# Gated linear attention and a ternary feed-forward layer on eight cores: both parts in one program, weight loads and a first layer moved into the last chunks

### What is the reference?

```python
def reference(x, W_q, W_k, W_v, Wg_K, bg_K, Wg_C, bg_C, W_o, W1, b1, W2, b2):   # x: (8, 4096, 1024), H = 16, DK = DV = 64
    xn = _layernorm(x, axis=-1)
    # attention part
        aK = jax.nn.sigmoid(proj(Wg_K, DK, bg_K) / TAU)
        aC = jax.nn.sigmoid(proj(Wg_C, DK, bg_C) / TAU)
        def step(carry, inp):
            S_K, C_QV, G = carry
            q_t, k_t, v_t, aK_t, aC_t = inp
            gate_outer = aK_t[..., :, None] * aK_t[..., None, :]
            S_K_gated = gate_outer * S_K
            C_QV_prev = aC_t[..., None] * C_QV
            k_t_C = jnp.einsum('bhk,bhkv->bhv', k_t, C_QV_prev)
            G = aK_t[..., None] * G + k_t[..., :, None] * k_t_C[..., None, :]
            S_K = S_K_gated + k_t[..., :, None] * k_t[..., None, :]
            C_QV = C_QV_prev + q_t[..., :, None] * v_t[..., None, :]
            S_C = jnp.einsum('bhij,bhjv->bhiv', S_K, C_QV)
            o_t = jnp.einsum('bhk,bhkv->bhv', q_t, S_C - G)
            return ((S_K, C_QV, G), o_t)
        return out @ W_o
    # feed-forward part, both weights made ternary
        def _ternary(w):
            scale = jnp.maximum(jnp.mean(jnp.abs(w)), 1e-08)
            w_t = jnp.clip(jnp.round(w / scale), -1.0, 1.0)
            return w + jax.lax.stop_gradient(w_t - w)
        h = jax.nn.gelu(xn @ _ternary(W1).T + b1, approximate=False)
        out = h @ _ternary(W2).T + b2
    return x + attention(xn) + feed_forward(xn)
```

### Which lines change?

- One block holds both parts; each engine runs its `_a` function and then its `_b` function. The tensors of the second part lie over those of the first, the ternary weights in pieces (`W1T` in two halves, `W2T` in three) over tiles that come free one after another.
- SyncE issues the 16 W1 loads (half slices) in chunks 29 and 30, 19 of the 32 W2 loads behind them, and the other 13 when the last state steps are done.
- The second part starts with the last tile, whose input is still in `xn_fm`. Its first layer is now pieces (`f1`) in the gaps of the last two chunks, evicted by a Gelu from `pD` to `h_fm[0]`. From then on the order is first layer of the next tile, second layer of this one, with two buffers of h.
- In step d the products with the identity that carried the old states into PSUM are gone. VectorE adds the old state to the new sum (`sumst`) and then scales it: five operations for three.
- At the start only tile 0's input is normalized and turned; chunks 2 and 3 are turned by transfers in chunk 0. The loads of x for them wait for `wk`.
- The gap order is changed a little, `out_sb` has one buffer, and GpSimd's `spread` runs on its waits alone.

```diff
@@ -32,19 +32,27 @@
     wo = [("wo", c - 1, 0), ("wo", c - 1, 1)]
     q = [("q", i, u) for u in range(4)]
     k = [("k", i, u) for u in range(4)]
-    with_gc = [gc[0], cum[0][0], gc[1]]
     if c % 2 == 0:
-        gaps = [gk, with_gc, [v[0], cum[0][1]], [v[1], cum[1][0]], [wo[0], cum[1][1], wo[1]] + col,
-                q[0:2], q[2:3], q[3:4]]
+        gaps = [gk, gc + cum[0][0:1], [v[0], cum[0][1]], [v[1], cum[1][0]], wo + cum[1][1:2],
+                q[0:2] + col, q[2:3], q[3:4]]
     else:
-        gaps = [k[0:2], k[2:4], gk, with_gc, [v[0], cum[0][1]], [cum[1][0], v[1], cum[1][1]],
-                wo[0:1] + col, wo[1:2]]
+        gaps = [k[0:2], k[2:4], gk, [gc[0], cum[0][0], gc[1], cum[0][1]], [v[0], cum[1][0]],
+                [v[1], cum[1][1]], wo[0:1] + col, wo[1:2]]
     def there(u):
         if u[0] in ("q", "k"):
             return u[1] < CH // 2
         return 0 <= u[1] < CH
+    def ffn(a, b):
+        return [("f1", f) for f in range(a, b)]
+    if c == CH - 2:
+        return [[u for u in g if there(u)] for g in gaps[:5]] + [ffn(0, 3) + col, ffn(3, 6), ffn(6, 9)]
+    if c == CH - 1:
+        return [ffn(9, 13), ffn(13, 17), ffn(17, 21), ffn(21, 25), ffn(25, 29), ffn(29, 32),
+                wo[0:1], wo[1:2]]
     return [[u for u in g if there(u)] for g in gaps]
...
@@ -52,7 +60,6 @@
     out = [("tp", cc, h) for cc in range(2) for h in range(2)]
     out += [("g", 0, 0, 0), ("g", 0, 0, 1), ("cum", 0, 0, 0), ("cum", 0, 0, 1)]
     out += [("g", 0, 1, 0), ("g", 0, 1, 1), ("cum", 0, 1, 0), ("cum", 0, 1, 1)]
-    out += [("tp", cc, h) for cc in range(2, 4) for h in range(2)]
     out += [("q", 0, u) for u in range(4)] + [("k", 0, u) for u in range(4)]
     return out + [("v", 0, 0), ("v", 0, 1), ("col", 0)]
...
+def first_ln(c, CH):
+    if c == 0:
+        return 2
+    return c + 3 if c % 2 == 1 and c + 3 < CH else None
...
@@ -221,6 +237,40 @@
             rowst = sbA("rowst", [32, 128], F32)
             colst = sbA("colst", [128, 32], F32)
+        with contextlib.ExitStack() as ctxB:
+            sbB = lambda name, shape, dt: ctxB.enter_context(nc.sbuf_tensor(name, shape, dt))
+            W1T = [sbB("W1T%d" % i, [128, 8 * 2048], BF16) for i in range(2)]
+            W2Ta = sbB("W2Ta", [128, 16 * D], BF16)
+            h0 = sbB("h_fm0", [128, 32 * 256], BF16)
+            W2Tb = sbB("W2Tb", [128, 11 * D], BF16)
+            W2Tc = sbB("W2Tc", [128, 5 * D], BF16)
+            h_fm = [h0, sbB("h_fm1", [128, 32 * 256], BF16)]
+            xB = sbB("xB_sb", [128, 4 * D], F32)
+            yp_sb = sbB("yp_sb", [128, 2 * D], BF16)
+            b2_bc = sbB("b2_bc", [128, D], F32)
+            outB = sbB("outB_sb", [128, 2 * D], F32)
+            f1_banks = [pU[0], pU[1], pB[0], pB[1]]
+            f2_banks = [pT, pS, pD[0], pD[1]]
+            def w2_piece(f, at, n):
+                t, b = (W2Ta, f) if f < 16 else (W2Tb, f - 16) if f < 27 else (W2Tc, f - 27)
+                return t[:, D * b + at:D * b + at + n]
+            def w1_piece(f, k):
+                at = 2048 * k + 128 * (f % 16)
+                return W1T[f // 16][:, at:at + 128]
+            def load_w2(e, f):
+                e.dma_start(w2_piece(f, 0, D), dw2s[:, 128 * f:128 * (f + 1)],
+                            transpose=True).then_inc(q_w2t, 16)
+            def chunk_at(m):
+                return 2 * (NT - 1 - m // 2) + m % 2
             def half(t, q, p):
                 return t[64 * q:64 * (q + 1), 128 * p:128 * (p + 1)]
...
@@ -307,18 +357,40 @@
                     e.dma_start(wstage[0][at:at + 1, :], dbgk.ap()[None, :]).then_inc(q_bg, 16)
                     e.dma_start(wstage[0][at + 1:at + 2, :], dbgc.ap()[None, :]).then_inc(q_bg, 16)
                 e.dma_start(b1_st[:, :], db1.ap().rearrange("(c p) -> c p", p=128)).then_inc(q_b1, 16)
-                for cc in range(4):
-                    load_x(cc + 2)
+                e.wait_ge(q_w["wk"], 16)
+                load_x(2)
+                load_x(3)
+                turn_kp(0)
+                turn_z(0)
                 e.wait_ge(s_lo, 1)
                 load_w(0)
                 load_w(1)
-                turn_kp(0)
-                turn_z(0)
                 store_xn(0)
-                store_xn(1)
                 left = None
+                def load_w1(half, k):
+                    if k == 0:
+                        e.wait_ge(q_scr[0], 16 * 16)
+                        e.wait_ge(q_scr[1], 16 * 16)
+                        e.wait_ge(s_dense, dense.at[(("k", NT - 1, 3), ("g", CH - 1, 1, 1))[half]] + 1)
+                    e.dma_start(W1T[half][:, 2048 * k:2048 * (k + 1)],
+                                dw1s[2048 * half:2048 * (half + 1), 128 * k:128 * (k + 1)],
+                                transpose=True).then_inc(q_w1t[half], 16)
                 for c in range(CH):
+                    ln = first_ln(c, CH)
                     for s in range(8):
+                        if ln is not None and s in (1, 3):
+                            turn_xn(ln + s // 2)
+                            if ln + 2 + s // 2 < CH:
+                                load_x(ln + 2 + s // 2)
+                        if c == 0 and s == 5:
+                            store_xn(1)
+                        if c == CH - 3 and s >= 2:
+                            load_w1(0, s - 2)
+                        elif c == CH - 2 and s < 2:
+                            load_w1(0, s + 6)
+                        elif c == CH - 2:
+                            load_w1(1, s - 2)
                         if c % 2 == 0:
                             if s == 3 and c + 1 < CH:
                                 turn_kp(c + 1)
@@ -328,13 +400,9 @@
                             if s == 6 and c > 0:
                                 store_yp(c - 1)
                         else:
-                            if s in (1, 3) and c + 3 + s // 2 < CH:
-                                turn_xn(c + 3 + s // 2)
-                                if c + 5 + s // 2 < CH:
-                                    load_x(c + 5 + s // 2)
                             if s == 5 and c + 1 < CH:
                                 turn_kp(c + 1)
-                                if c + 4 < CH:
+                                if (c + 3) // 2 < NT - 2:
                                     store_xn((c + 3) // 2)
                             if s == 6 and c + 1 < CH:
                                 turn_z(c + 1)
@@ -342,10 +410,78 @@
                             if left is not None:
                                 after_tern(left)
                             left = tern_at[(c, s)]
+                        if c == CH - 2 and s == 0:
+                            after_tern(left)
+                        if c == CH - 2 and s == 7:
+                            load_w1(1, 6)
+                            load_w1(1, 7)
+                            e.wait_ge(q_scr[0], 16 * 32)
+                            e.wait_ge(q_scr[1], 16 * 32)
+                            e.wait_ge(s_dense, dense.at[("v", CH - 1, 1)] + 1)
+                            for f in range(8):
+                                load_w2(e, f)
+                            e.wait_ge(s_Kn, CH)
+                            e.wait_ge(s_X, CH)
+                            e.wait_ge(s_sp[1], CH)
+                            e.wait_ge(s_dense, dense.at[("cum", CH - 1, 1, 1)] + 1)
+                            e.wait_ge(q_xn[0], 16 * (NT - 1))
+                            e.wait_ge(q_xn[1], 16 * (NT - 1))
+                            for f in range(16, 27):
+                                load_w2(e, f)
                     if c % 2 == 1:
                         store_yp(c - 1)
-                after_tern(left)
                 store_yp(CH - 1)
+            def sync_b(e):
+                def load_xn(p):
+                    t = NT - 1 - p
+                    if p == 2:
+                        e.wait_ge(s_dense, dense.at[("f1", 31)] + 1)
+                    else:
+                        e.wait_ge(s_f1, 32 * (p - 2))
+                    e.wait_ge(q_xs[t % 2], 16 * (NT // 2 - 1))
+                    e.dma_start(xn_fm[t % 2][:, :],
+                                dxn[128 * t:128 * (t + 1), :]).then_inc(q_xnl[t % 2], 16)
+                def load_xb(m):
+                    if m >= 4:
+                        e.wait_ge(s_y, 2 * (m - 4) + 2)
+                    e.dma_start(xB[:, (m % 4) * D:(m % 4 + 1) * D],
+                                dx[L * chunk_at(m):L * (chunk_at(m) + 1), :]).then_inc(q_xb[m % 4], 16)
+                def load_yp(m):
+                    if m >= 2:
+                        e.wait_ge(s_half, m - 1)
+                    e.dma_start(yp_sb[:, (m % 2) * D:(m % 2 + 1) * D],
+                                dyp[L * chunk_at(m):L * (chunk_at(m) + 1), :]).then_inc(q_ypl[m % 2], 16)
+                e.wait_ge(s_ST, NG)
+                for f in range(27, 32):
+                    load_w2(e, f)
+                e.wait_ge(s_st, NG)
```

(185 more changed lines are left out.)

178 lines of the change are left out of this document (41 added, 137 removed).

### Where does the old version spend its time?

The page is one execution under the profiler, slowest core; times in us unless marked ns, Lnnn a source line. Parts: engine busy times, 40 slices in busy tenths (PEclk is TensorE's granted clock), DMA queues, the critical chain, the costliest instruction groups (busy, mean ns, idle before and its releaser), DMA issues.

```text
span 2127.3 us, 46194 instructions; the slowest of 8 cores (2113.8 to 2127.3 us)
## 1 busy us (share of the span) xinstructions
PE 1930.6 (91%) x18368; PEld 1248.2 (59%) x18368; DVE 754.6 (35%) x1307; ACT 888.8 (42%) x1676; POOL 46.2 (2%) x43
## 2 busy tenths in 40 slices
PE   3799999999999989989996269999999999999999
PEld 1466655666556655556563146666666666666665
DVE  2154555545566666656644011111111111111010
ACT  3255666656666566556642122222222222222222
POOL 1000000000000000000000000000000000000000
PEclk9899999999999999999997589999999999999999
DMA  9954445544465555646612991111111111111100
GB/s 177 175 128 113 118 132 145 139 104 121 132 168 152 157 157 167 165 131 153 145 31 52 196 198 60 60 60 60 57 54 60 60 60 60 60 60 60 60 21 21
DMA packets 226056, 225.02 MB, mean 106 GB/s; under 512 B 170260, under 2 KB 170420, under 8 KB 225848
## 3 DMA queue, kind: packets, MB, share of 16 engines
q1 hardware_dynamic: 219464, 208.95, 36.8%
q0 software_dynamic: 6384, 13.11, 4.0%
HBM read 143.38 MB, written 50.33 MB: 91 GB/s over the span
## 4 chain that ended last, share of the span: by engine, by line
PE 82%; DMA 5%; SPq 5%; ACT 3%; issue 2%; DVE 1%; another core or an unknown queue 0%; ACTq 0%; POOL 0%; DVEq 0%; POOLq 0%
PE pD L423 14%; PE pD L995 10%; PE pU L981 10%; PE pB L981 10%; PE pD L404 10%; PE pD L446 6%; PE pT L995 5%; PE pS L995 5%; DMA wstage<-w 2%; SPq L945 2%; SPq L948 2%; DMA wgc_sb<-wgc 2%; PE pD L419 1%; PE pU L459 1%; PE pT L530 1%
## 5 line engine op out<-in xcount | busy, mean ns | idle before, releaser
L1007 ACT ACTIVATE h_fm<-pU,b_sb 128x256 bf16<-128x256 f32 x256 | 121.4, 474 | 535.5 <-PE pU L981 535.5
L981 PE MATMUL pU<-xnB_fm,W1T 128*128 128x256 bf16 x2048 | 246.2, 274 | 52.1 <-DMA W1T<-w1scr 52.1
L981 PEld LDWEIGHTS pU<-xnB_fm,W1T 128*128 128x128 bf16 x2048 | 201.1, 98 | 79.6 <-issue 52.5
L981 PE MATMUL pB<-xnB_fm,W1T 128*128 128x256 bf16 x2048 | 245.4, 273 | 0.0
L995 PE MATMUL pD<-W2T,h_fm 128*128 128x512 bf16 x1024 | 223.6, 379 | 0.0
L981 PEld LDWEIGHTS pB<-xnB_fm,W1T 128*128 128x128 bf16 x2048 | 200.9, 98 | 23.7
L995 PEld LDWEIGHTS pD<-W2T,h_fm 128*128 128x128 bf16 x1024 | 100.0, 98 | 121.0
L1007 ACT ACTIVATE h_fm<-pB,b_sb 128x256 bf16<-128x256 f32 x256 | 121.4, 474 | 103.0 <-PE pB L981 103.0
L1035 DVE TENSOR_TENSOR outB_sb<-pT,xB_sb 128x512 f32<-128x512 f32 x16 | 11.1, 691 | 358.6 <-PE pT L995 358.6
L616 ACT ACTIVATE e_scr<-pD 128x512 f32<-128x512 f32 x128 | 76.4, 597 | 147.3 <-PE pD L423 144.0
L446 PE MATMUL pD<-wo_sb,attn 128*128 128x512 bf16 x512 | 122.1, 382 | 14.3 <-ACT out_sb L630 11.6
(11 more groups left out here) (124 smaller groups left out, 2572.4 us busy)
## 6 DMA issues: line engine op xcount, KB each, us to landing
wstage<-w SPq DMA_DIRECT2D x128, 512.0 KB, 4.9
x_sb<-x SPq DMA_DIRECT2D x32, 512.0 KB, 4.6
xB_sb<-x SPq DMA_DIRECT2D x32, 512.0 KB, 4.4
y<-outB_sb SPq DMA_DIRECT2D x32, 512.0 KB, 2.9
xnpart<-xn_fm SPq DMA_DIRECT2D x16, 512.0 KB, 3.6
ypart<-out_sb SPq DMA_DIRECT2D x32, 256.0 KB, 2.8
w1scr<-wout SPq DMA_DIRECT2D x32, 256.0 KB, 4.9
w2scr<-wout SPq DMA_DIRECT2D x32, 256.0 KB, 5.1
```

Source lines behind the costliest of these rows:

```text
L981: mm = e.matmul(out, W1T[:, FF * k + 128 * fc:FF * k + 128 * (fc + 1)], xnB[ti % 2][:, 256 * k:256 * (k + 1)], start=(k == 0), stop=(k == ...
L1007: e.activation(h_fm[:, 256 * fc:256 * (fc + 1)], f1_banks[fc % 4][:, 0:256], AF.Gelu, bias=b1_sb[:, fc:fc + 1]).then_inc(s_h, 1)
```

### What were the times without the change?

| | before |
|---|---|
| time, median of 3 (lowest to highest) | 2130.81 us (2128.8 to 2135.01) |
| the profiled execution: time, span of its slowest core | 2128.81 us, 2127.3 us |
| TensorE matmuls busy | 1930.6 us (91%) |
| VectorE / ScalarE busy | 754.6 us (35%) / 888.8 us (42%) |
| 16 matmuls of the first layer on the chain (L981), so 256 of a tile | 1.75 us, so 28.0 us |
| VectorE, 128x512 from PSUM (L1035) / 128x256 from PSUM (L791) | 0.69 us / 0.42 us |
| SyncE's queue, one W2 slice (L948) | 1.27 to 2.22 us |

### What was expected?

TensorE was taken to bound the first part (busy 469 of 494 us) and be full in the second, but not between them. Seam 85 + sums 22 + start 6 - collisions 5 = 108 us saved: 2023 us, range 2000 to 2052 us.

### Faster or slower?

Change in run time: -4.5%.

The changed kernel takes 2037.82 us (median of 4, 2036.05 to 2039.86) against 2131.12 us: a ratio of 0.9548, 95% interval 0.9512 to 0.9585. That is 93 us less; 108 were forecast, and the time lies in the range of the prediction.

A forecast was written before the change was run, and what follows sets the result against it.

The forecast's parts named there:

- sum for the seam: Between the parts: early weight loads and the first layer in the last chunks' gaps remove 100 - 15 = 85 us, before collisions.
- longer last chunks: Last chunk, with room for part of the 28 us first layer: its end was expected some 15 us later.
- transfers that collide: Near the seam: 5 us taken off the gain for colliding transfers.
- W2 in time: Second part: late W2 slices should land under the second tile's first layer, 28 us long.
- The start: Kernel start: losing two transposes and early x loads ahead of the weights saves about 6 us.
- moving the sums: Every half chunk: dropping identity products (0.34 and 0.11 us, times 64 is 29 us) leaves 22 us after VectorE's share.
- VectorE would absorb most of it: Half chunks: VectorE, 54% busy, absorbs most, not all, of two more sums from PSUM, about 1.1 us a half chunk.

### Why was the prediction right, and which term was wrong?

**Main cause.** The change saves 93 us because TensorE no longer stands idle while the weights load between the parts. Before, it did nothing for 47 us after the last chunk (core 7, first row) and then ran one first layer at a clock of 0.86, waiting for W2 until 1259.3 us; in the changed kernel it works 29.87 of the 33 us between the last chunk and the second layer (core 0, second row):

```profile
1160.00:1207.00 47.00, 0.00 (x0) 0.00 (x0) 0.00 (x0) 0.36 (x1) 0.62 (x1) 0.52 0.97 190
```

```profile
1164.00:1197.00 33.00, 29.87 (x257) 25.77 (x256) 0.00 (x0) 15.31 (x33) 0.62 (x1) 0.95 0.87 193
```

By the mean of the cores the seam (from chunk 30 to the first second layer, and one first layer less behind it) gave 82.5 of 96.8 us. The runs share it out. One program with the new tile order, loads still behind the last chunk: 24 us, as a second first layer runs under the loads. Loads issued early: 28 us more in those stages (31 in the whole time, from 2086.5 to 2055.3 us). The first layer put into the gaps of the last chunks: 30 us more, about half of it because it hides a wait for a store. The prediction's sum for the seam, 100 us less 15 for longer last chunks less 5 for transfers that collide, was 80, and its mechanism is the one that the runs show.

**The last chunks.** The prediction had the last chunk end some 15 us later, with the first layer in the gaps. From the start of chunk 30 to the end of the last output product it is 71.3 us for 54.1, so 17 us longer (mean of the cores): chunk 30 takes 35.1 us for 29.5, and chunk 31 takes 36.2 at full clock for 24.5, which before ran partly at 1.2 GHz.

**W2 in time.** The forecast that the late slices land under the second tile's first layer held: that layer ends and the second layer starts at 1197.3 us, with no wait. What the prediction did not see is that `out_sb`, from which ScalarE's last outputs are stored, has one buffer, and that its store queues behind W2 loads. In the changed kernel ScalarE waits 7.8 us for it and TensorE then 3.1 us for ScalarE; with the first layer behind the chunks TensorE waited 20.8 us. The rows of the changed kernel:

```profile
ACT out_sb L814 <- DMA ypart<-out_sb: 7.8, 1, 7.8
...
PE pU L740 <- ACT h_fm L898: 3.1, 1, 3.1
```

**The start.** 6 us were forecast from two transposes fewer and x loads that no longer stand ahead of the weights, and 5.2 came; no run changed the start alone.

**The wrong term: moving the sums.** The prediction gave 22 us to taking the identity products, which carried the old states into PSUM, from TensorE: 64 times 0.45 us, less a part for VectorE. It was worth nothing: with the products put back and all else as in the changed kernel, chunks 0 to 29 took 1001.9 us against 1002.7. Two errors met.
- The products were worth 10.4 us, not 29. With neither products nor sums TensorE's busy time in chunks 4 to 13 fell by 0.34 us in each half chunk (315.51 to 308.75 us over 20), and the half chunk got shorter by 0.24. In chunks 14 to 27 only 0.11 came, while the time at 1.2 GHz rose from 5.1 to 12.4 us. At 1.2 GHz work takes nearly twice as long (in the last chunk of before, eight products of `wo` took 3.11 us, most of it at that clock; elsewhere eight take 1.82 to 1.90), so 7.3 us more of it lose up to half, 3.6 us by this estimate; with those back the 0.11 would be 0.24. The Trainium skill, page "TensorE: Matmul & The Clock Gate", section "HAM oscillation — how this bites in real kernels", reckons the loss in the same way, as the time at the lower clock times one half.
- VectorE's two sums were not absorbed: they cost 11.2 us, at a VectorE that was 54% busy. The 128x512 sum took 680 ns and the 128x256 sum 423 ns. The Trainium skill, page "VectorE: DVE Perf Modes", section "The TRN2 errata — SBUF-src ops pay a fixed extra latency per instruction", gives (N + 151) / 0.96 ns for an fp32 sum, as an estimate 691 and 424 ns here, and the trace agrees within 2%. The prediction's 1.1 us a half chunk for the two was right in size (VectorE's busy time grew by 0.91); what was wrong is that VectorE would absorb most of it. In chunks 4 to 13 TensorE waited 3.6 us for VectorE's SS on one core, a wait that is in neither kernel without the sums. In chunks 14 to 27 the waits read as a delay that goes by VectorE's rounding of the weights and ScalarE's softplus (`spK`); that path was not tested alone.

**The term left out: the order of the pieces.** The 9 us that chunks 0 to 29 did give come from the new order in which TensorE does the pieces between the state steps. With the old order put back, and VectorE's decay where it was, these chunks took 1014.4 us, 12 more than changed and 3 more than before, of which only the 12 are clear of the noise. The prediction gave this part of the diff no number. Its 22 us in the sum met 9 us of another source; so it missed by 13 us in this part and not by 22, which is luck.

**Left open.** Which of the moved pieces makes the order better was not tried piece by piece. The slowest core gained less than the mean (92.8 us by the profiled spans against 96.8), as the cores' spans lie further apart than before (17 us, before 13.5); the cause was not isolated. Time at 1.2 GHz in chunks 14 to 27 differs by core from 3.4 to 23.9 us in the changed kernel and is a likely part of it.

### What carries over to other kernels?

Look first for the place where the busiest engine stands still: a load phase between two parts can be worth most of its length once its tiles come free earlier, and here the seam gave 82 of 97 us. Work taken off an engine that was 95% busy was worth about a third of its time on the chain (10 of 29 us), and work given to one that was half busy was not free, as other engines wait for it in program order: price both sides with a run that has neither. When loads are put early into a queue, look at which small store of the same queue now stands behind them.

### What did the runs show of the hardware?

- The granted clock of TensorE fell more often with the identity products gone: in chunks 14 to 27 it was at 1.2 GHz for 5.1 us with the identity products, 12.4 without them and 14.5 with VectorE's sums in their place. In the same three kernels TensorE waited 9.9, 12.3 and 15.6 us there for ScalarE's softplus; in the kernel before, which also has the products, it waited 11.5 us and the clock was low for 6.0, so these waits alone do not settle how often it falls. On the changed kernel's slowest core all five falls came during a wait for it or within 2 us of its end, waits of 1.7 to 3.8 us each.
- A 256 KB store issued behind 19 transposing loads of 256 KB held ScalarE for 22.7 us; with 11 of them moved behind the store it held it for 6.4.
- With the transposing loads of W1 and W2 in flight the core moved 152 to 193 GB/s at a DMA share of 0.87 to 1.01, in the last chunks as at the seam of before (190 GB/s).
